# One block for the front and the expert stage of an adaLN mixture-of-experts layer

### What does this kernel compute?

```python
def _dispatch_compute(xf, top_expert, w1, w2, capacity):
    tokens, hs = xf.shape
    tpe = jnp.bincount(top_expert, length=NUM_EXPERTS)
    indices = jnp.argsort(top_expert)
    ...
    xe = jnp.where(valid[..., None], xf[tok_idx], 0.0)
    h = jax.nn.gelu(jnp.einsum('ech,ehf->ecf', xe, w1), approximate=True)
    ye = jnp.einsum('ecf,efh->ech', h, w2)
    ...
def _L0_attn_ref(x, Wqkv, bqkv, Wout, bout):
    qkv = jnp.einsum('btd,de->bte', x, Wqkv) + bqkv
    q, k, v = jnp.split(qkv, 3, axis=-1)
    q = q / jnp.linalg.norm(q, axis=-1, keepdims=True)
    k = k / jnp.linalg.norm(k, axis=-1, keepdims=True)
    kv = jnp.sum(k * v, axis=-2, keepdims=True)
    out = q * kv
    return jnp.einsum('btd,de->bte', out, Wout) + bout
...
h = _layernorm(x, axis=-1) * (1 + ca) + sa
x = x + ga * _L0_attn_ref(h, L0_attn_Wqkv, L0_attn_bqkv, L0_attn_Wout, L0_attn_bout)
h = _layernorm(x, axis=-1) * (1 + cb) + sb
x = x + gb * _L0_ffn_ref(h, L0_ffn_router_w, L0_ffn_w1, L0_ffn_w2, L0_ffn_bias)
```

### What was edited?

Both stages now put their programs into one block: each engine runs its front part and then its expert part. Semaphores belong to the whole kernel; the expert tensors still lie where the front tensors lay. Each engine waits before its expert part until the front stage has ranked, shared, made h2 and stored x1 for all batches. The scatters of a batch go by choice, first choices first, each choice with its own pair of semaphores. The first block's load waits for the first choices alone, the load of the first second-choice block for the second choices. VectorE waits for both before the second block's first rest, since that buffer may lie over h2 or row. The first expert's two weights are split ahead of the first block's rows. The expert functions are otherwise moved only. Below, changes of indentation are left out.

```diff
+        sb, ps = memory(first)
+        front, done = attend_and_route(nc, sb, ps, sem, x_rows, Wqkv, bqkv, Wout, bout, router_w, ffn_bias, cond,
+                                       wmod, gates_dram, out_rows, expert_in, ident, w1, w2, w1_raw, w2_raw)
+        first.close()
+        sb, ps = memory(second)
+        back = experts(nc, sb, ps, sem, w1, w2, w1_raw, w2_raw, in_blocks, ident, gates_dram, out_flat, done)
+
+        with nc.Block() as block:
+            @block.sync
+            def _(sp):
+                front.sync(sp)
+                back.sync(sp)
...
     x1 = sb("x1", [P, J, D])
+    h2 = sb("h2", [P, 2, J, RW])
+    row = sb("row", [P, 2, J * K], U32)
...
-    scattered = [sem("scattered0"), sem("scattered1")]
+    scattered = [[sem(f"scattered{k}{t}") for t in range(2)] for k in range(K)]
...
-            sp.wait_ge(first_w_in, 32)
         sp.wait_ge(x1_out, 16 * B)
...
-                for j in range(J):
             for k in range(K):
+                for j in range(J):
                     at = row[:, par, j * K + k:j * K + k + 1]
                     pool.indirect_dma_start(out=expert_in,
                                             out_offset=bass.IndirectOffsetOnAxis(ap=at, axis=0),
                                             in_=h2[:, par, j], in_offset=None,
                                             bounds_check=ROWS - 1, oob_is_err=False
-                                                ).then_inc(scattered[par], 16)
+                                            ).then_inc(scattered[k][par], 16)
...
         def labelled(m, i, par):
             if m > 1:
-                    pool.wait_ge(scattered[par], 16 * J * K * i)
+                for k in range(K):
+                    pool.wait_ge(scattered[k][par], 16 * J * i)
...
-            pool.wait_ge(biased_out, 16 * B)
-            for par in (0, 1):
-                pool.wait_ge(scattered[par], 16 * J * K * B // 2)
...
         def shifted(m, i, par):
             dve.wait_ge(s["h2c_ready"], m + 1)
             if m > 1:
-                    dve.wait_ge(scattered[par], 16 * J * K * i)
+                for k in range(K):
+                    dve.wait_ge(scattered[k][par], 16 * J * i)
...
         def rows_out(m, i, par):
             dve.wait_ge(s["rowf_ready"], m + 1)
             if not isinstance(m, int) or m > 1:
-                    dve.wait_ge(scattered[par], 16 * J * K * i)
+                for k in range(K):
+                    dve.wait_ge(scattered[k][par], 16 * J * i)
...
+    def front_over(engine):
+        engine.wait_ge(ends.ranked, B)
+        engine.wait_ge(ends.shares_ready, B)
+        engine.wait_ge(ends.h2_ready, B)
+        engine.wait_ge(ends.x1_out, 16 * B)
+
+    def rows_landed(engine, k):
+        for par in (0, 1):
+            engine.wait_ge(ends.scattered[k][par], 16 * J * B // 2)
...
         def load_block(m):
+            if m in (0, NB):
+                rows_landed(sp, m // NB)
             after(sp, xT_done, m - 1)
             after(sp, meta_ready, m - 1)
             sp.dma_start(xin[:, m % 2], in_blocks[m]).then_inc(xin_in[m % 2], 16)
 
+        front_over(sp)
         load_block(0)
         load_block(1)
         load_weights(1)
...
+        front_over(pool)
         pool.memset(so_far[:, :, :, :], 0.0).then_inc(cleared, 1)
         meta(0)
         gather_gates(0)
         pool.wait_ge(cleared, 1)
+        pool.wait_ge(ends.biased_out, 16 * B)
         gather_so_far(0)
...
+        act.wait_ge(ends.first_w_in, 32)
+        front_over(act)
         w1_top(0)
-            x_hi(0)
         w2_top(0)
+        x_hi(0)
...
+        front_over(pe)
         turn_x(0)
...
         def g_rest(m, q):
             dve.wait_ge(ghi_ready, PAIRS * m + q + 1)
+            if m == 1 and q == 0:
+                rows_landed(dve, 0)
+                rows_landed(dve, 1)
...
+        front_over(dve)
         w1_rest(0)
-            x_lo(0)
         w2_rest(0)
+        x_lo(0)
```

More of the change, by code:

```diff
@@ L1 @@
 from contextlib import ExitStack
+from dataclasses import dataclass
 import concourse.bass as bass
@@ L43, in adaln_moe_kernel, with memory @@
     in_blocks = expert_in.rearrange("(m p j) d -> m p j d", p=P, j=J)
-    with ExitStack() as whole:
-        def tensors(ctx):
+    with ExitStack() as whole, ExitStack() as first, ExitStack() as second:
+        def memory(ctx):
             def sb(name, shape, dt=F32):
@@ L61, in adaln_moe_kernel, with _ @@
         w2_raw = sb("w2_raw", [P, FC, D])
[L63 to L69, removed]
+        sb, ps = memory(first)
[9 more added lines that the diff above has]
+                back.sync(sp)
+            @block.gpsimd
+            def _(pool):
+                front.gpsimd(pool)
+                back.gpsimd(pool)
+            @block.scalar
+            def _(act):
+                front.scalar(act)
+                back.scalar(act)
+            @block.tensor
+            def _(pe):
+                front.tensor(pe)
+                back.tensor(pe)
+            @block.vector
+            def _(dve):
+                front.vector(dve)
+                back.vector(dve)
+@dataclass
+class Engines:
+    sync: object
+    gpsimd: object
+    scalar: object
+    tensor: object
+    vector: object
+@dataclass
+class Ends:
+    first_w_in: object
+    ranked: object
+    shares_ready: object
+    h2_ready: object
+    x1_out: object
+    biased_out: object
+    scattered: object
 def attend_and_route(nc, sb, ps, sem, x_rows, Wqkv, bqkv, Wout, bout, router_w, ffn_bias, cond, wmod,
@@ L1042, in experts, with sync, gate_rows_of, load_x @@
-def experts(nc, sb, ps, sem, w1, w2, w1_raw, w2_raw, in_blocks, ident, gates_dram, out_flat):
+    def sync(sp):
+        sp.dma_start(cond_sb[:, :], cond).then_inc(cond_in, 16)
+        def gate_rows_of(m):
+            return gates_dram[m * GATES:(m + 1) * GATES, :].unsqueeze(0)
+        def load_x(m):
+            after(sp, "x1_ready", m - XDEEP + 1)
+            sp.dma_start(xt[:, m % XDEEP], x_rows[m]).then_inc(x_in[m % XDEEP], 16)
+        def load_gates(m):
+            after(sp, "h2_ready", m - GDEEP + 1)
+            after(sp, "wog_ready", m - GDEEP + 1)
+            sp.dma_start(gates[:, m % GDEEP], gate_rows_of(m)[:, CB:GA + 1]
+                         .broadcast_to([P, 3, D])).then_inc(gates_in[m % GDEEP], 16)
+        def store_x1(m):
+            after(sp, "x1_ready", m + 1)
+            sp.dma_start(out_rows[m], x1[:, :, :]).then_inc(x1_out, 16)
+        zero_rows = expert_in.rearrange("(s z q r) d -> z s q r d", s=K * E, z=ZSTORES, r=ZROWS)
+        def store_zeros(z):
+            to = zero_rows[z]
+            sp.dma_start(to, zeros[:, :, :]).then_inc(zeros_out[z // (ZSTORES // 2)], 16)
+        wmod_rows = wmod.rearrange("(c p) n -> p c n", p=P)
+        sp.dma_start(wmod_sb[:, :, 0:2 * D], wmod_rows[:, :, 0:2 * D]).then_inc(wmod_in, 16)
+        load_x(0)
+        sp.dma_start(wqkv_sb[:, :, :], Wqkv.rearrange("(c p) n -> p c n", p=P)).then_inc(wqkv_in, 16)
+        sp.dma_start(bkv_f[0:48, :], bqkv[D:3 * D].unsqueeze(0).broadcast_to([48, 2 * D])).then_inc(bqkv_in, 16)
+        sp.dma_start(wmod_sb[:, :, 2 * D:6 * D], wmod_rows[:, :, 2 * D:6 * D]).then_inc(wrest_in, 16)
+        sp.dma_start(bias_rows[:, 0, :], ffn_bias[0, 0:1, :].broadcast_to([B, D])).then_inc(bias_in, 16)
+        sp.dma_start(bias_rows[:, 1, :], bout.unsqueeze(0).broadcast_to([B, D])).then_inc(bias_in, 16)
+        load_x(1)
+        with nc.allow_non_contiguous_dma(reason="256 values, once"):
+            sp.dma_start(bq_in[:, :], bqkv[0:D].rearrange("(c p) -> p c", p=P)).then_inc(small_in, 16)
+        sp.dma_start(wout_sb[:, :, :], Wout.rearrange("(c p) n -> p c n", p=P)).then_inc(small_in, 16)
+        sp.dma_start(router_sb[:, :, :], router_w.rearrange("(c p) n -> p c n", p=P)).then_inc(small_in, 16)
+        load_x(2)
+        sp.wait_ge(s["zeros_ready"], 2)
+        for z in range(0, 4):
+            store_zeros(z)
+        sp.wait_ge(s["gates_ready"], 1)
+        by_batch = gates_dram.rearrange("(b g) d -> b g d", g=GATES)
+        sp.dma_start(by_batch[:, 0:4], gate_rows[:, 0:4]).then_inc(gates_out, 16)
+        for g, at in WIDE.items():
+            sp.dma_start(by_batch[:, at:at + J], gate_rows[:, g].unsqueeze(1).broadcast_to([B, J, D])
+                         ).then_inc(gates_out, 16)
+        sp.wait_ge(gates_out, 48)
+        for m in (0, 1):
+            load_gates(m)
+        load_x(3)
+        for z in range(4, 11):
+            store_zeros(z)
+        def ahead(n):
+            if n < B:
+                store_x1(n)
+            if n + 4 < B:
+                load_x(n + 4)
+            if n + 2 < B:
+                load_gates(n + 2)
+            if n == 0:
+                for z in range(11, ZSTORES):
+                    store_zeros(z)
+        for n in range(B - 4):
+            ahead(n)
+        sp.dma_start(w1_raw[:, :, :], w1[0].rearrange("(c p) f -> p c f", p=P)).then_inc(first_w_in, 16)
```

(284 more changed lines are left out.)

1465 lines of the change are left out of this document (566 added, 899 removed).

### What did one profiled run look like?

How to read it: one execution, slowest core, us unless ns; L and a number is a source line. 1 busy time by engine, 2 the same in 40 slices (tenths; PEclk the granted TensorE clock), 3 DMA queues, 4 the chain that set the end, 5 groups by cost and what they waited for, 6 DMA issues and landing times.

```text
span 1180.9 us, 19252 instructions
## 1 busy us (share of the span) xinstructions
PE 1103.7 (93%) x7158; PEld 984.1 (83%) x7158; DVE 615.0 (52%) x1519; ACT 557.6 (47%) x901; POOL 622.3 (53%) x661
## 2 busy tenths in 40 slices
PE   6897999999996099999999999999999999999995
PEld 4786888888885079999999999999999999999995
DVE  7476888888876144444434434434433543444342
ACT  3565767676753064434434434444434533443330
POOL 1013546354555462557557565574574664855745
PEclk9998999999996589999999999999999999999998
DMA  8995675767864352323522432432432332322312
GB/s 304 328 291 161 154 200 151 184 172 158 251 137 133 97 177 90 112 75 101 163 85 91 160 103 76 152 120 72 151 102 89 130 120 85 110 79 78 103 55 71
DMA packets 55581, 161.53 MB, mean 137 GB/s; under 512 B 11317, under 2 KB 19976, under 8 KB 53440
## 3 DMA queue, kind: packets, MB, share of 16 engines
q0 software_dynamic: 29184, 83.40, 25.8%
q1 hardware_dynamic: 26304, 76.91, 18.7%
HBM read 101.61 MB, written 67.83 MB: 143 GB/s over the span
## 4 chain that ended last, share of the span: by engine, by line
PE 64%; DMA 0%; DVE 0%; issue 0%; ACT 0%; POOL 0%; POOLq 0%
PE ps_y L1236 10%; PE ps_y L1238 10%; PE ps_y L1237 10%; PE ps_h L1222 10%; PE ps_h L1224 10%; PE ps_h L1223 10%; PE ps_x L1208 2%; DMA xin<-expert_in 0%; DVE xT_lo L1260 0%; ACT xT_hi L1165 0%; POOL out_dram L1135 0%; DVE y L1286 0%; DVE y L1293 0%; POOLq L1135 0%
## 5 line engine op out<-in xcount | busy, mean ns | idle before, releaser
L1275 DVE TENSOR_TENSOR g_lo<-g,g_hi 128x1024 fp32r<-128x1024 f32 x128 | 156.9, 1226 | 409.5 <-ACT g_hi L1184 409.5
L1180 ACT ACTIVATE g<-ps_h 128x1024 f32<-128x1024 f32 x128 | 131.2, 1025 | 413.4 <-PE ps_h L1224 413.4
L1236 PE MATMUL ps_y<-w_hi,g_hi 128*128 128x256 f32 x1024 | 291.6, 285 | 0.7 <-issue 0.7
L1238 PE MATMUL ps_y<-w_hi,g_lo 128*128 128x256 f32 x1024 | 288.5, 282 | 0.0
L1237 PE MATMUL ps_y<-w_lo,g_hi 128*128 128x256 f32 x1024 | 287.9, 281 | 0.0
L1135 POOL DMA_INDIRECT out_dram<-y,ids x128 | 136.6, 1067 | 207.5 <-DVE y L1293 173.7
L339 POOL DMA_INDIRECT expert_in<-h,row x128 | 132.3, 1033 | 170.8 <-DVE h L923 94.7
L1222 PE MATMUL ps_h<-xT_hi,w_hi 128*128 128x512 f32 x512 | 203.3, 397 | 2.5 <-DVE xT_lo L1260 2.5
L1224 PE MATMUL ps_h<-xT_hi,w_lo 128*128 128x512 f32 x512 | 202.9, 396 | 0.0
L1223 PE MATMUL ps_h<-xT_lo,w_hi 128*128 128x512 f32 x512 | 202.4, 395 | 0.0
L1236 PEld LDWEIGHTS ps_y<-w_hi,g_hi 128*128 128x128 f32 x1024 | 192.8, 188 | 4.9 <-issue 0.8
(11 more groups left out here) (174 smaller groups left out, 1688.4 us busy)
## 6 DMA issues: line engine op xcount, KB each, us to landing
expert_in<-zeros SPq DMA_DIRECT2D x16, 1040.0 KB, 15.4
xin<-expert_in SPq DMA_DIRECT2D x32, 520.0 KB, 3.7
w_raw<-in_L_ffn_w SPq DMA_DIRECT2D x16, 1024.0 KB, 6.0
xt<-in_L_attn_x SPq DMA_DIRECT2D x16, 512.0 KB, 6.2
xt<-gates_dram POOLq DMA_DIRECT2D x16, 512.0 KB, 9.6
out_dram<-x SPq DMA_DIRECT2D x16, 512.0 KB, 5.2
out_dram<-gates_dram POOLq DMA_DIRECT2D x16, 512.0 KB, 7.5
gates<-gates_dram SPq DMA_DIRECT2D x16, 384.0 KB, 6.3
```

Source lines behind the costliest of these rows:

```text
L1236: pe.matmul(to, g_hi[:, par, f, rows], w2_hi[:, w, f], start=(f == 0), stop=False)
L1238: last = pe.matmul(to, g_lo[:, par, f, rows], w2_hi[:, w, f], start=False, stop=(f == FC - 1))
L1275: dve.tensor_tensor(g_lo[:, m % 2, 2 * q:2 * q + 2], g[:, q % 2], g_hi[:, m % 2, 2 * q:2 * q + 2].bitcast(F32), ALU.subtract).then_inc(glo ...
```

### How long did it take before?

| what | value |
| --- | --- |
| time, median of 3 runs | 1181.11 us (1180.84 to 1181.46) |
| the profiled execution, its time | 1182.64 us |
| the profiled execution, its span | 1180.9 us |
| TensorE busy in the span | 1103.7 us, 93% |
| VectorE, ScalarE, GpSimd busy | 615.0, 557.6, 622.3 us |
| TensorE from 386 to 398 us | busy 0.00 us, granted clock 0.50 |
| TensorE from 398 to 406 us | busy 0.00 us, granted clock 0.50 |
| TensorE from 414 to 420 us | busy 4.17 us, granted clock 0.50 |
| TensorE from 440 to 480 us | busy 40.00 us, granted clock 1.00 |
| TensorE from 480 to 1181 us | busy 687.72 of 701 us, granted clock 0.99 |

### What was predicted before the run?

Bound by a chain while TensorE idles: last h2, eight GpSimd scatters, block end, first expert loads. Transposes 13 us earlier, less 3 us, gives 10 us off 1181.1; predicted 1171.0 us, range 1167.0 to 1175.0 us.

### Faster or slower?

Run time went down by 0.97%.

The changed kernel takes 1170.43 us (median of 6 runs, 1166.77 to 1174.63) against 1181.28 us (6 runs, 1178.73 to 1186.66): a ratio of 0.9903 with a 95% interval of 0.9881 to 0.9925, or 10.85 us.

The account below looks back on a forecast made before the run.

Parts of the forecast that it names:

- The boundary costs some 8 us: Between the stages: last scatter should land near 399.3 us, yet the load starts at 407.26; boundary costs some 8 us.
- Waiting for the first-choice scatters alone saves four issues of 1.28 us, 5.1 us: Before the first load: it waits only for first-choice scatters, the last issued at 391.70 us instead of 396.81.
- The load of rows keeps its 4.1 us: From first load of expert rows to first transposes: still 4.1 us, so transposes could start near 398.4 us.
- VectorE's passes hold the scatters up by 2 to 3 us: Beside the scatters: two VectorE passes splitting the first weights may hold GpSimd's scatters up by 2 to 3 us.
- The split ends before the rows land, so it is off the path: At the hand-over: the first weights' split, from about 385 to 392 us, ends before the expert rows land.
- The added waits cost about 0.5 us: In the front stage: doubled waits on scatters, 14 iterations on VectorE and GpSimd, may add about 0.5 us.
- The rival: Front pipeline: waits and new order cost 16 iterations 0.9 us each, 14 us lost against 10, 1185 us; slower: chance 0.03.

### Why was the prediction right?

The prediction gave 1171.0 us, a gain of 10 us; measured are 1170.43 us, a gain of 10.85 us with an interval of about 9 to 14 us. The main cause is that the block boundary between the two stages is gone. With both stages in one block and nothing else changed, the first load of expert rows started 15.64 us after the last h2 pass (VectorE's last instruction for the rows that are scattered) instead of 23.59, and the kernel took 1171.4 us against 1181.9.

Its steps, one by one:

- **The boundary costs some 8 us.** It was read as the gap between the time at which the last scatter should have landed (issue plus 2.5 us) and the start of the load. Shown: with the boundary gone and still all eight scatters waited for, the load followed the last issue by 2.48 us instead of 10.45, a gain of 7.95 us. What of the boundary takes these 8 us isn't shown: from 399.0 to 406.9 us the trace before has no busy engine and no DMA packet.
- **Waiting for the first-choice scatters alone saves four issues of 1.28 us, 5.1 us.** With the load waiting for both choices again, it started 5.28 us later, and the kernel took 1175.46 us.
- **The load of rows keeps its 4.1 us.** This step missed a little. From its start to the first transposes the load took 4.4 us in the changed kernel, where scatters are still in flight, 4.9 us with the split of the first weights held back until the first choices had landed, and 5.7 us with only VectorE's part of it held back. With no scatter in flight it took 3.6 us (the load waiting for both choices), 4.1 us (the kernel before) and 4.5 us (one block and nothing else changed). The second expert's weights, which are now loaded right behind the rows, don't account for it, since they are in the 3.6 us case too. Waiting for the first choices therefore brought 4.5 us at the first product. The Trainium skill (DMA: Bandwidth & Descriptors, "Issuing engines are not separate DMA queues") says that transfers issued from several engines run on the same DMA engines and interleave, which fits the direction; the runs here don't separate this from the spread between single loads.
- **VectorE's passes hold the scatters up by 2 to 3 us.** In the changed kernel the first two scatters took 2.97 and 1.84 us; with the passes held back until the first choices had landed they took 1.07 and 1.01 us and the load started 2.75 us earlier. The evidence in the kernel before was one issue of 2.34 us beside one such pass. The cost is a wait for the rest of the pass: each scatter that began inside one ended 0.85 to 0.94 us after the pass did. ScalarE's passes aren't seen to cost anything: with only VectorE's held back, a scatter beside one of ScalarE's took 1.07 us. By the Trainium skill (SBUF — State Buffer, "Who interferes with whom") a VectorE instruction with two SBUF inputs contends with a GpSimd instruction that reads SBUF. The trace agrees: `w_lo` is made from two SBUF tensors, the scatter takes its row numbers from SBUF, and the issues grew where they began inside such a pass, while a gather that began inside a VectorE pass with one input in PSUM took 0.94 us.
- **The split ends before the rows land, so it is off the path.** VectorE's last pass ended at 389.85 us, and the transposes began at 399.11. The split's only price is the hold-up of the scatters.
- **The added waits cost about 0.5 us.** No cost is seen. From the first to the last h2 pass it took 302.0 us before, 301.6 after, and 301.4 in one block with a single pair of semaphores, as before. Other profiles of the changed front program gave 300.5 to 303.7 us, so this term is below what a profile resolves. The rival, that the waits cost each of 16 front iterations 0.9 us and the kernel takes 1185 us, is out.

The three parts add up: 7.95 for the boundary, plus 5.28 for the first choices, less 2.75 for the split, is 10.48 us at the load, where the two profiles show 10.39. Two small misses went opposite ways: the load of rows took 0.2 us longer, and the 0.5 us for the added waits didn't show. That they nearly cancel is luck. At the first product the gain is 10.19 us, and from there to the end both kernels take the same (765.07 and 765.19 us), because TensorE bounds all that follows. The spans differ by 2.1 us more, ahead of the last h2 pass. This isn't shown to be the change's: the pass began at 381.54 us in the changed kernel and at 383.60 us with the split held back, where the front program is the same, so the front stage varies by as much from one profile to the next.

The choice order and the early split together are worth less than they look. One block alone took 1171.4 us, all three parts 1170.4 us, and their intervals overlap. In the traces the two parts bring 2.55 us at the first product (24.52 against 21.97 us after the last h2 pass), since the early split gives back about half of what the waits by choice win. It needn't: with the split held back until the first choices had landed, the first product came after 19.72 us. The kernel took 1170.1 us, too close to 1170.4 for its runs to tell the two apart.

### What carries over to other kernels?

When TensorE bounds the later stage and stands idle at a stage boundary, price the boundary from the trace: time from the issue of the last transfer to the first work of the next stage, less the usual landing of such a transfer. What is over (8 us here) is the price of the boundary, and semaphores on just the buffers that change hands win it back. Work moved into the gap should not disturb the chain that ends it: here VectorE's passes over the weights held up GpSimd's scatters, and they fit as well under the load of rows, where they held up nothing that was waited for. Whether the total time gains by that is not resolved by the runs.

### What did the runs show of the hardware?

An indirect transfer that GpSimd issued inside one of VectorE's passes over the weights waited that pass out. In the six profiles 45 issues began inside such a pass (128x2048, 2.29 us, both inputs in SBUF); each ended 0.81 to 0.94 us after the pass, so they took 1.84 to 3.00 us. The seven that began inside the pass with one input in PSUM (`xT_lo`) took 0.94 or 0.95 us, as without any pass. What counts here is when the issue starts: one issued ahead of a pass took the usual time (0.97 us at 392.99 us, with VectorE's pass starting at 393.36, in the kernel with only VectorE's passes held back).

The granted clock after the idle gap rose at different times. Read in steps of 0.5 us, it went from 0.50 to 1.00 about 5.0 us after the first product in the kernel before and 5.1 us in the changed kernel. It took 2.9 us with one block and nothing else changed, 4.5 us with only VectorE's passes held back, 5.4 us with the whole split held back and 5.5 us with the load waiting for both choices. The 128x512 matmuls took 0.63 us ahead of the rise and 0.39 us behind it. The time from the first product to the end was shorter by 1.1 us and 0.4 us in the first two of these variants than in the changed kernel (764.12 and 764.83 against 765.19 us), and within 0.2 us of it in the other two. The idle time ahead of the transposes was 23.3 and 19.4 us in the first two, 18.6 and 25.3 us in the other two, 31.0 us before and 20.8 us after, so its length alone doesn't order them. What does is left open.
